# Second layer's attention: multiplying the reciprocals of the row sums into four heads' outputs instead of into each head's probabilities

**Trace summary.** The page is one execution under the profiler, slowest core; times in us unless marked ns, Lnnn a source line. Parts: engine busy times, 40 slices in busy tenths (PEclk is TensorE's granted clock), DMA queues, the critical chain, the costliest instruction groups (busy, mean ns, idle before and its releaser), DMA issues. The chain is left out here.

```text
span 399.7 us, 6691 instructions; the slowest of 8 cores (391.3 to 399.7 us)
## 1 busy us (share of the span) xinstructions
PE 356.7 (89%) x2346; PEld 286.4 (72%) x2346; DVE 229.2 (57%) x537; ACT 226.8 (57%) x628; POOL 162.5 (41%) x203
## 2 busy tenths in 40 slices
PE   2779999899999999999999999999787799988994
PEld 1658667686766777677788777779784667657994
DVE  2375756567485666756530143643758977623865
ACT  2177968779596886968763003743345557811330
POOL 2425245266483745834111010497629930000322
PEclk9999999999999999999999999999897668888887
DMA  7139400201010000100000003032150500000000
GB/s 207 55 132 276 122 2 2 66 2 66 2 26 2 2 26 0 29 2 27 2 1 2 0 2 132 0 107 63 44 158 2 157 0 2 2 0 2 1 2 26
DMA packets 6512, 17.49 MB, mean 44 GB/s; under 512 B 1488, under 2 KB 2128, under 8 KB 6096
## 3 DMA queue, kind: packets, MB, share of 16 engines
q1 hardware_dynamic: 6480, 17.07, 14.0%
HBM read 16.81 MB, written 0.26 MB: 43 GB/s over the span
## 5 line engine op out<-in xcount | busy, mean ns | idle before, releaser
L515 ACT ACTIVATE a_probs<-bank,a_nmax 128x512 f32<-128x512 f32 (+3 forms) x128 | 67.0, 536 | 3.5 <-DVE a_nmax L602 2.7
L602 DVE TENSOR_REDUCE a_nmax<-bank 128x1 f32<-128x512 f32 (+3 forms) x128 | 55.1, 481 | 22.3 <-PE bank L360 21.5
L356 PE MATMUL bank<-a_k_t,a_q_t 128*128 128x256 f32 (+2 forms) x256 | 60.4, 352 | 3.8 <-DVE a_q_t L625 3.3
L319 PE MATMUL bank<-a_w_qkv,x_t 128*128 128x384 f32 x192 | 43.7, 368 | 14.3 <-DVE a_w_qkv L632 6.7
L526 ACT COPY a_probs_t<-bank 128x512 f32<-128x512 f32 (+1 forms) x96 | 45.0, 528 | 12.7 <-PE bank L373 12.2
L319 PEld LDWEIGHTS bank<-a_w_qkv,x_t 128*128 128x128 f32 x192 | 35.0, 204 | 16.4 <-issue 6.8
L373 PE MATMUL bank<-ident,a_probs 128*128 128x128 f32 x320 | 42.9, 273 | 0.0
L356 PEld LDWEIGHTS bank<-a_k_t,a_q_t 128*128 128x128 f32 x256 | 37.4, 191 | 6.9 <-issue 5.3
L699 POOL TENSOR_TENSOR a_qk<-a_q_cos,a_q_sin 128x320 f32<-128x320 f32 x32 | 27.8, 868 | 34.4 <-DVE a_q_sin L595 34.4
L392 PE MATMUL bank<-a_probs_t,a_v 128*64 128x512 f32 (+3 forms) x256 | 38.0, 438 | 0.5
L373 PEld LDWEIGHTS bank<-ident,a_probs 128*128 128x128 f32 x320 | 35.6, 141 | 0.5
(11 more groups left out here) (157 smaller groups left out, 722.6 us busy)
## 6 DMA issues: line engine op xcount, KB each, us to landing
a_w_raw<-in_w_qkv SPq DMA_DIRECT2D x8, 384.0 KB, 3.5
a_w_raw<-in_w_experts SPq DMA_DIRECT2D x5, 512.0 KB, 3.6
a_ug_raw<-in_w_ug SPq DMA_DIRECT2D x8, 256.0 KB, 3.0
a_w_out<-in_w_o SPq DMA_DIRECT2D x1, 2048.0 KB, 14.3
f_a_raw<-in_w_experts SPq DMA_DIRECT2D x4, 512.0 KB, 4.1
down<-in_w_dp SPq DMA_DIRECT2D x1, 1024.0 KB, 5.5
f_a_raw<-in_w_qk SPq DMA_DIRECT2D x1, 1024.0 KB, 4.8
a_o_t<-in_x_cols SPq DMA_DIRECT2D x1, 512.0 KB, 4.1
```

Source lines behind the costliest of these rows:

```text
L319: mm = pe.matmul(project_bank(i, t)[:, 0:COLS], x_t[s][:, kc, t * P:(t + 1) * P], w_qkv[m][:, i % RING, kc, :], start=(s, m, kc) == (*TERM ...
L356: pe.matmul(s_bank[c][:, col:col + wide], q_t[:, h, t * P:(t + 1) * P], k_t[m][:, 0:wide], start=(m == 0 and (t, col) == tiles[0]), stop=F ...
L515: e = act.activation(probs[:, h % 2, PROB_AT[t]:PROB_AT[t] + w], s_bank[c][:, col:col + w], ACT.Exp, bias=nmax[:, h % 2, s:s + 1], accum_o ...
L602: m = dve.tensor_reduce(nmax[:, h % 2, s:s + 1], s_bank[c][:, col:col + (t + 1) * P], AX, ALU.max, negate=True)
```

**Old kernel.**

| what | value |
|---|---|
| time, median of 3 runs | 398.08 us (396.27 to 398.25) |
| the profiled execution's own time | 401.49 us |
| its span, slowest core (core 7) | 399.7 us |
| spans of the 8 cores | 391.3 to 399.7 us |
| mean granted TensorE clock, cores 0 to 5 | 0.970 to 0.990 |
| mean granted TensorE clock, cores 6 and 7 | 0.935 and 0.931 |
| PE busy | 356.7 us (89%) |
| DVE busy | 229.2 us (57%) |
| ACT busy | 226.8 us (57%) |
| POOL busy | 162.5 us (41%) |

**Task.**

```python
x = _layernorm(x + _L0_attn_ref(x, L0_attn_Wq, L0_attn_Wkv, L0_attn_Wo))
x = _layernorm(x + _L0_ffn_ref(x, ...))
x = _layernorm(x + _L1_attn_ref(x, L1_attn_w_attn, L1_attn_w_proj))
x = _layernorm(x + _L1_ffn_ref(x, ...))

def _L1_attn_ref(x, w_attn, w_proj):        # x: (4, 512, 256), 16 heads
    q, k, v = split(x @ w_attn)
    att = softmax(where(causal, q @ k.T / sqrt(16), -inf))
    return (att @ v) @ w_proj
```

**Modification.** The exponentials stay as they are. Each head's row sums are kept, and after four heads VectorE inverts the group's eight columns at once. GpSimd widens them, 32 columns to a head, between its weight splits (before its steps 1, 3 and 4, and after the last). TensorE transposes the two wide tiles, ScalarE copies the result out, and VectorE multiplies it into the group's outputs as it takes them out of PSUM. VectorE takes the second of a head's two banks of transposed probabilities, ScalarE the first. The wide reciprocals and their transposes use room of the queries' tiles; bank `misc` now holds the turned reciprocals, and `s_bank[1]` takes its place for the projection.

```diff
+            WIDEN_BEFORE = [1, 3, 4]
-            rowsum = tmp("rowsum", [P, AHEAD, OWN])
-            rinv = tmp("rinv", [P, AHEAD, OWN])
+            rowsum = tmp("rowsum", [P, H1, OWN])
+            rinv = tmp("rinv", [P, H1, OWN])
...
-            out_bank = (misc, s_bank[0])
+            out_bank = (s_bank[1], s_bank[0])
+            def wide_rinv(g):
+                return signed[:, g, :].bitcast(F32)
...
                     def turn(h):
-                        pe.wait_ge(normalised, h + 1)
+                        pe.wait_ge(exped, (h + 1) * OWN)
...
-                            after(pe, probs_t_ready, (h - 1) * 2 + c + 1)
+                            after(pe, taken[c], h)
...
+                    def spread_rinv(g):
+                        pe.wait_ge(widened, g + 1)
+                        after(pe, spread_ready, g)
+                        for s in range(OWN):
+                            mm = pe.transpose(misc[:, s * P:(s + 1) * P], wide_rinv(g)[:, s * P:(s + 1) * P], ident[:])
+                        mm.then_inc(spread_out, 1)
                     def pv(g):
-                        pe.wait_ge(probs_t_ready, 2 * HPG * (g + 1))
+                        for c in range(2):
+                            pe.wait_ge(taken[c], HPG * (g + 1))
...
                         if h < H1 - 1:
                             turn(h)
+                        if h % HPG == 1 and h > 1:
+                            spread_rinv(h // HPG - 1)
...
                     turn(H1 - 1)
                     pv(G1 - 1)
+                    spread_rinv(G1 - 1)
...
-                    keep_clock(pe, s_bank[1], 14)
+                    keep_clock(pe, misc, 14)
...
# ScalarE
                     def take_turned(h):
...
-                        for c, w in enumerate((512, PROBS1 - 512)):
-                            act.wait_ge(turned, h * 2 + c + 1)
-                            act.copy(probs_t[:, h % TURNED, 512 * c:512 * c + w], t_bank[c][:, 0:w]).then_inc(probs_t_ready, 1)
-                    def take_pv(g):
-                        act.wait_ge(pv_done, g + 1)
-                        act.copy(o_t[:, g, :], pv_bank[:, 0:TO]).then_inc(o_ready, 1)
+                        act.wait_ge(turned, h * 2 + 1)
+                        act.copy(probs_t[:, h % TURNED, 0:512], t_bank[0][:]).then_inc(taken[0], 1)
+                    def take_spread(g):
+                        act.wait_ge(spread_out, g + 1)
+                        if g == 0:
+                            act.wait_ge(q_ready, G1)
+                        act.copy(q_s[:, g, :], misc[:, 0:TO]).then_inc(spread_ready, 1)
...
# VectorE
-                    def normalise(h):
-                        dve.wait_ge(exped, h * OWN + OWN)
-                        dve.reciprocal(rinv[:, h % AHEAD, :], rowsum[:, h % AHEAD, :]).then_inc(inverted, 1)
-                        dve.wait_ge(inverted, h + 1)
-                        for s in range(OWN):
-                            at = probs[:, h % AHEAD, PROB1_AT[s]:PROB1_AT[s] + KEYS[s]]
-                            m = dve.tensor_scalar(at, at, rinv[:, h % AHEAD, s:s + 1], None, ALU.mult)
-                        m.then_inc(normalised, 1)
+                    def invert(g):
+                        at = slice(g * HPG, (g + 1) * HPG)
+                        dve.wait_ge(exped, (g + 1) * HPG * OWN)
+                        dve.reciprocal(rinv[:, at, :], rowsum[:, at, :]).then_inc(inverted, 1)
+                    def take_turned(h):
+                        if h >= TURNED:
+                            dve.wait_ge(pv_done, (h - TURNED) // HPG + 1)
+                        dve.wait_ge(turned, h * 2 + 2)
+                        dve.tensor_copy(probs_t[:, h % TURNED, 512:PROBS1], t_bank[1][:, 0:PROBS1 - 512]).then_inc(taken[1], 1)
+                    def take_pv(g):
+                        dve.wait_ge(pv_done, g + 1)
+                        dve.wait_ge(spread_ready, g + 1)
+                        dve.tensor_tensor(o_t[:, g, :], pv_bank[:, 0:TO], q_s[:, g, :], ALU.mult).then_inc(o_ready, 1)
...
-                    normalise(0)
                     for h in range(H1):
                         if h + 2 < H1:
                             maxima(h + 2)
-                        if h + 1 < H1:
-                            normalise(h + 1)
+                        if h % HPG == HPG - 1:
+                            invert(h // HPG)
+                        take_turned(h)
+                        if h % HPG == 2 and h > HPG:
+                            take_pv(h // HPG - 1)
+                    take_pv(G1 - 1)
...
# GpSimd
+                    def widen(g):
+                        pool.wait_ge(inverted, g + 1)
+                        pool.tensor_copy(wide_rinv(g).rearrange("p (s h r) -> p s h r", s=OWN, h=HPG),
+                                         rinv[:, g * HPG:(g + 1) * HPG, :].rearrange("p h (s o) -> p s h o", o=1).to_broadcast(
+                                             [P, OWN, HPG, ROWS1])).then_inc(widened, 1)
                     for n in range(W2_EARLY, W2_STEPS):
+                        if n - W2_EARLY in WIDEN_BEFORE:
+                            widen(WIDEN_BEFORE.index(n - W2_EARLY))
...
+                    for g in range(len(WIDEN_BEFORE), G1):
+                        widen(g)
```

More of the change, by code:

```diff
@@ L1096, in build @@
                 asem(n) for n in ("queries_done", "q_rounded", "q_ready", "q_joined"))
-            scored, maxed, exped, inverted, normalised = (
-                asem(n) for n in ("scored", "maxed", "exped", "inverted", "normalised"))
-            turned, probs_t_ready, pv_done, o_ready = (asem(n) for n in ("turned", "probs_t_ready", "pv_done", "o_ready"))
+            scored, maxed, exped, inverted = (asem(n) for n in ("scored", "maxed", "exped", "inverted"))
+            widened, spread_out, spread_ready = asem("widened"), asem("spread_out"), asem("spread_ready")
+            turned, pv_done, o_ready = (asem(n) for n in ("turned", "pv_done", "o_ready"))
+            taken = [asem(f"taken{c}") for c in range(2)]
             out_done, sums, stats_done, var_ready, rstd_ready, normed = (
                 asem(n) for n in ("out_done", "sums", "stats_done", "var_ready", "rstd_ready", "normed"))
-            out_bank = (misc, s_bank[0])
+            out_bank = (s_bank[1], s_bank[0])
             x_bank, xo_bank = bank[1], bank[0]
             query_bank = (x_bank, xo_bank)
+            def wide_rinv(g):
+                return signed[:, g, :].bitcast(F32)
             TURN1_AT = [kt * 2 * P if kt < PARTS else PARTS * 2 * P + (kt - PARTS) * P for kt in range(TT)]
@@ L1234, in exp @@
                                            s_bank[(h % 2) * OWN + s][:, 0:KEYS[s]], ACT.Exp, bias=nmax[:, h % AHEAD, s:s + 1],
-                                           accum_out=rowsum[:, h % AHEAD, s:s + 1]).then_inc(exped, 1)
+                                           accum_out=rowsum[:, h, s:s + 1]).then_inc(exped, 1)
                     def take_turned(h):
@@ L1260, in _ @@
                         take_turned(h)
-                        if h % HPG == 1 and h > HPG:
-                            take_pv(h // HPG - 1)
-                    take_pv(G1 - 1)
+                        if h % HPG == 1 and h > 1:
+                            take_spread(h // HPG - 1)
+                    take_spread(G1 - 1)
                 @block.vector
```

**Effect.** Change in run time: -2.9%.

The changed kernel took 385.69 us (median of 4 runs, 384.98 to 387.1) against 397.88 us before (median of 4, one more than in the table above, 396.27 to 398.25): 12.2 us less, a ratio of 0.9705 with a 95% interval of 0.9673 to 0.9737. Some executions are several us longer, with a lower granted clock on the cores of one die; no median, range or ratio in this document counts them.

The account below looks back on a forecast made before the run. VectorE was taken to bound the head loop while GpSimd splits weights, then TensorE. Terms -6.2 - 1.5 + 0.9 + 1.1 = -5.7 us gave 392.4 us; predicted 392.0 us, range 388.5 to 396.0.

Parts of the forecast that it names:

- VectorE as the limit of the head loop while GpSimd splits weights: Second layer's head loop, first half: VectorE busy 11.59 of 12.00 us and TensorE only 9.66, so VectorE bounds it.
- TensorE as the limit behind that: Second half of the head loop, GpSimd idle: TensorE bounds it, at 2.52 us a head.
- -6.2 us for the first six heads: First six heads fall from 3.56 to TensorE's pace of 2.52 us a head: 6.2 us less.
- -1.5 us for an earlier start: Start of the head loop: the first head's transposes start about 1.5 us earlier.
- +0.9 us for turning the reciprocals: Turning the wide reciprocals adds some 0.3 us of TensorE to each of three groups in the loop, about 0.9 us.
- +1.1 us at the loop's end: After the last value products and ScalarE copy: two transposes, a ScalarE copy and a VectorE product, estimated 1.1 us more.
- the normalising pair as the part that grows: Two TENSOR_SCALARs a head in the loop: 2.62 us for head 0 beside GpSimd, 0.75 us for head 6, GpSimd idle.
- 2.52 us a head: Second half of the loop: one group's value products follow the last group's after 10.07 us, taken as TensorE's pace.
- TensorE's busy share of 11.97 of 12.00 us: Head loop once GpSimd is idle: TensorE's busy time, read as TensorE bounding that half.
- ScalarE loses copies: Head loop: VectorE gets half the copies out of PSUM, estimated under half a microsecond a head, and ScalarE loses them.
- The feared way to a slower kernel: TensorE's clock staying low until 336 us, heads at some 4 us, end near 403 us; slower overall had chance 0.05.

**Why the prediction was right in kind and wrong in size.**

The prediction forecast 392.0 us. It had VectorE as the limit of the head loop while GpSimd splits weights, TensorE as the limit behind that, and added up -6.2 us for the first six heads, -1.5 us for an earlier start, +0.9 us for turning the reciprocals and +1.1 us at the loop's end.

**The main cause.** The kernel became 12.2 us faster mainly because VectorE no longer normalises each head with a pair of fast SBUF to SBUF TENSOR_SCALARs while GpSimd splits weights. The pair takes 0.75 us alone. Beside GpSimd it took up to 3.6 us, since its instructions and GpSimd's went in turns, and the first heads came at GpSimd's 3.5 us a split. The longest pair of core 0 in the kernel before:

```profile
318.75 2.37 POOL L1329 TENSOR_TENSOR dp<-a_w_raw,dp 128x1024 fp32r<-128x1024 f32 x1
318.82 3.62 DVE L1293 TENSOR_SCALAR a_probs<-a_probs,a_rinv 128x256 f32<-128x256 f32 x2
321.05 1.11 POOL L1327 CAST w_late<-a_w_raw 128x1024 fp32r<-128x1024 f32 x1
```

Four runs show it; the stage is the time from the attention's first score to the next stage's first transposes (55.7 us before and 45.1 us after on core 0). With the splits moved behind the loop of the kernel before, the stretch from head 0's transposes to the first value products fell from 16.3 to 9.3 us. With the normalising kept but done by an instruction whose second input lies in PSUM, the kernel took 391.5 us and the stage 6.2 us less than before. The changed kernel with one copy moved back to ScalarE takes 46.9 us for the stage; with a pair of the same size added to it, unread and unwaited for, beside unbroken splits, the stage grew by 6.8 us and the kernel took 395.7 us. And one VectorE copy more a head in the kernel before, out of PSUM, changed nothing (ratio 1.0022, 0.9978 to 1.0066). The Trainium skill, SBUF — State Buffer, "Who interferes with whom", says that VectorE's two-port modes, which `tensor_scalar` can enter, share a port pair with GpSimd as an exclusive lock, held for the whole instruction, while a VectorE instruction with at most one SBUF input outside those modes does not contend. The runs agree with that rule: 0.75 to 3.6 us for the pair, an unmoved 1.14 us for the form with one SBUF input and one in PSUM.

**Right: what swells; half right: what held the loop first.** The prediction took VectorE as the limit while GpSimd works and the normalising pair as the part that grows. It missed that GpSimd's instructions, not VectorE's sum of work, set the pace: 0.42 us more work a head on VectorE left the stretch at 16.3 us.

**Wrong: the pace that is left.** This is the step that failed. The prediction took 2.52 us a head, read from the half of the head loop in which GpSimd is idle, as TensorE's own pace, and priced the first six heads at 6 x (3.56 - 2.52) = 6.2 us. That figure was not a floor, for three reasons:

- It holds a quarter of a group's value products (1.78 us a group), which the first five heads do not have.
- It came from core 7, at about 0.8 of the full clock. A group took 10.07 us there and 9.1 to 9.4 us on a core at 1.00.
- Also at full clock that half was not TensorE's alone. Heads without value products came every 1.88 us on core 0, and ScalarE had no idle time between its two exponentials and two copies a head. With one of the copies moved back to ScalarE the changed kernel's heads came at 1.85 us, with that copy on VectorE at 1.6 us.

TensorE's busy share of 11.97 of 12.00 us with GpSimd idle was read as proof that it was the limit; its matmuls' ends are modelled, and a busy row hid a pace that could fall from 1.9 to 1.6 us. After the change ScalarE too is busy throughout such a head, so the pace that is left is probably ScalarE's; no run separates the two. Measured on core 0, the stretch from head 0's transposes to the first value products, which holds five heads, shrank by 16.3 - 8.1 = 8.2 us, where 6.2 us were forecast for six; on core 7, from whose rows the forecast was made, it shrank by 17.8 - 8.1 = 9.6 us.

**Wrong: the heads behind the first group.** They were priced at 0.9 us more, for turning the reciprocals; the prediction says that ScalarE loses copies and gives this no term. From the value products of group 0 to those of group 2 the changed kernel took 1.8 us less (16.73 instead of 18.56 us on core 0), mostly because the moved copy unloads ScalarE: with that copy put back the two groups took 18.12 us, so 1.4 us are the copy's and 0.4 us the rest. The turning itself is cheap: 0.38 us a group.

**Under-sized: the start and the end.** The first head's transposes came 2.6 us earlier relative to the first score, not 1.5. The end of the loop cost 2.0 us instead of 1.1. Behind the last value products it is 0.9 us, near what was forecast. The other 1.1 us stand before them, at the projection of the first three groups, which now waits for VectorE's product with the reciprocals (core 0 of the changed kernel):

```profile
333.50 2.83 PE L1210 MATMUL bank<-a_w_o,a_o_t 128*128 128x256 f32 x12 [1.01 <-DVE a_o_t L1319]
```

The prediction did not look there.

**The sum.** On core 0, -2.6 - 8.2 - 1.8 + 2.0 = -10.6 us, where -5.7 was forecast. The same 10.6 us by cause, from the runs on that core: 7.8 us are the splits beside the pair, 1.8 us head 0's normalising beside GpSimd's query products (the first stretch took 5.27 us with the splits moved away and 3.49 us after the change), 1.8 us the copy that ScalarE lost, and some 0.6 us the rest of normalising; the longer end, counted with both copies on ScalarE, takes 1.4 us back. This is an estimate, as it chains differences between kernels. The feared way to a slower kernel, a clock that stays at the lower level, did not come: the granted clock was 1.00 in the whole loop on all cores. Nor was the clock the main source of the gain: before, core 5 had 1.00 throughout the stage and still needed 16.0 us for the stretch that core 0, at a mean of 0.82, took 16.3 us for.

**Open.** The stage explains 10.6 us on core 0 (10.3 us on core 5); the other 1.6 us of the 12.2 are not traced to the change. In the profiled execution before, cores 6 and 7 ran the stage at 0.6 to 0.8 of the clock and took 3 to 5 us longer for it than core 0. Which of TensorE and ScalarE holds the 1.6 us a head that are left was not tried.

**What to carry to other kernels.**

When two engines go in step, price the relief by the new pace of the third, and take that pace from a stretch with the same work, at the same clock, in which only that engine is full: sum its instructions, and those of every other engine, for one head. Look for a VectorE instruction whose duration differs between stretches; here 0.75 against 2.5 us named the cause before any run. If such work must stay beside GpSimd, a nominally slower form can be the faster one: here 1.14 us with a PSUM operand instead of 0.75 us for the pair, and 391.5 us instead of 397.9 us for the kernel.

**What the runs showed of the hardware.**

- VectorE TENSOR_SCALAR, SBUF to SBUF, fp32: two instructions of 256 and 512 columns took 0.75 us with GpSimd idle and 1.4 to 3.6 us beside its casts and subtractions; a single one that was held up ended 0.1 to 0.3 us after a GpSimd instruction's end. GpSimd hardly suffered: mostly 1.10 against 1.04 us for the cast and 2.42 against 2.38 us for the subtraction.
- VectorE's maxima (0.42 us for 256 columns, 0.69 for 512) and copies out of PSUM (0.42 us for 256), and a pair of SCALAR_TENSOR_TENSORs with one input in SBUF and one in PSUM (1.14 us), took the same with GpSimd at work or idle.
- Work added to the engine that is held up in this way cost nothing: 0.42 us a head more on VectorE left the stretch from head 0's transposes to the first value products at 16.3 us.
